# Window attention on eight cores: every product on four array corners, v rearranged inside SBUF, PSUM as one ring of bank pairs

### What does this kernel compute?

```python
h = roll(group_norm(x, groups=32), (-4, -4), axis=(1, 2))
x_inp = h.reshape(nw, 64, 64)                 # nw windows of 64 tokens, 64 channels
q = (x_inp @ Wq).reshape(nw, 8, 64, 64) * 64 ** -0.5
k, v = split(x_inp @ Wkv)                     # both .reshape(nw, 8, 64, 64)
sim = einsum('bhid,bhjd->bhij', q, k) + pos_emb
attn = softmax(sim, axis=-1)
o = einsum('bhij,bhjd->bhid', attn, v).reshape(nw, 64, 512)
y = x + roll((o @ Wo + bo).reshape(b, h, w, 64), (4, 4), axis=(1, 2))
```

### What does the change do?

The projections use x and the weights as fp16 high and low parts on 64 partitions for each set, in three products (high-high, low-high, high-low). All products but the transposes and v's projection are 64x64 and go over four corners of the array, v's over two halves of its rows. v is kept in fp32, and one SBUF-to-SBUF DMA for each window and slice puts it where the weighing wants it. The weighing is fp32, one product for each corner. The output product runs once a step instead of once a tile. PSUM is one ring of four pairs of banks, used in one fixed order by everything, and each use waits until the pair's former content has been read. x_in has three buffers instead of two.

```diff
-        ring = [pb(f"ring{i}", [P, 512], F32) for i in range(RING)]
-        s_ps = [pb(f"s_ps{i}", [P, HEADS, L], F32) for i in range(WIN)]
-        pt_ps = pb("pt_ps", [P, HALF, P], F32)
-        o_ps = pb("o_ps", [P, HALF, SETS, L], F32)
+        ring = [[pb(f"ring{i}_{j}", [P, 512]) for j in range(2)] for i in range(PAIRS)]
...
+PARTS = ((0, 0), (1, 0), (0, 1))
+CORNERS = ((0, 0), (1, 1), (0, 1), (1, 0))
+        def wait_banks(eng, use):
+            wait(eng, free_of(use), 2 * (use_of[use] // PAIRS))
...
+                for piece in range(first, last):
+                    w, s = divmod(piece, SLICES)
+                    turned = v_turned[piece % V_FLYING]
+                    wait(sp, turned, 16 * ((V_PIECES * step + piece) // V_FLYING))
+                    to = w * L + s * UNIT_TOK
+                    sp.dma_start(v_sb[to:to + UNIT_TOK, step % 2].rearrange("p h a b d -> p h (a b d)"),
+                                 v_tok[w * L:(w + 1) * L, step % 2, s].rearrange("p a b d -> p (a b d)"))
...
+                pool.tensor_tensor(xs[:, step % 2, 1], xn[:, :], xs[:, step % 2, 0], ALU.subtract)
...
+                nc.scalar.activation(pt_sb[:, half * HALF:(half + 1) * HALF, :],
+                                     banks_of(use)[half][:, :].rearrange("p (h i) -> p h i", h=HALF), ACT.Copy)
...
+            def project_v(use):
+                for i, (x_part, w_part) in enumerate(PARTS):
+                    for st in range(SETS):
+                        r = slice(st * C, (st + 1) * C)
+                        last = mm(banks_of(use)[st][:, :],
+                                  xs[r, step % 2, x_part, SIDE + tile * P:SIDE + (tile + 1) * P],
+                                  w_qkv[r, w_part, 2 * INNER:3 * INNER], start=i == 0, stop=i == len(PARTS) - 1)
+            def project_qk(use):
+                for s in range(2):
+                    col = (INNER if kind == "k" else 0) + (2 * n + s) * DH
+                    for i, (x_part, w_part) in enumerate(PARTS):
+                        for st, w in CORNERS:
+                            r = slice(st * C, (st + 1) * C)
+                            last = mm(banks_of(use)[st][w * DH:(w + 1) * DH, s * SET_TOK:(s + 1) * SET_TOK],
+                                      w_qkv[r, w_part, col:col + DH],
+                                      xs[r, step % 2, x_part, w * SET_TOK:(w + 1) * SET_TOK],
+                                      start=i == 0, stop=i == len(PARTS) - 1)
+            def scores(slot):
+                for h in range(HEADS):
+                    for w, st in CORNERS:
+                        r = slice(w * DH, (w + 1) * DH)
+                        last = mm(banks_of(use)[w][st * L:(st + 1) * L, h * L:(h + 1) * L],
+                                  q_sb[r, step % 2, st, tile, h, :], k_sb[r, step % 2, st, tile, h, :],
+                                  start=True, stop=True)
+            def weigh(slot):
+                    for w, st in CORNERS:
+                        r = slice(w * L, (w + 1) * L)
+                        last = mm(banks_of(use)[w][st * DH:(st + 1) * DH, h * L:(h + 1) * L],
+                                  v_sb[r, step % 2, h, tile, st, :], pt_sb[r, h, st * L:(st + 1) * L],
+                                  start=True, stop=True)
+            def output(step):
+                for s in range(SLICES):
+                    for st, w in CORNERS:
+                        r = slice(st * DH, (st + 1) * DH)
+                        last = mm(banks_of(use)[st][w * C:(w + 1) * C, 0:SET_TOK], w_out[r, s, :],
+                                  o_sb[r, step % 2, s, w].rearrange("p a h t -> p (a h t)"),
+                                  start=s == 0, stop=s == SLICES - 1)
+            for step in range(STEPS + 1):
+                slot = TILES * step
+                project(part_ahead(step, 0))
+                scores(slot)
+                project(part_ahead(step, 1))
+                weigh(slot - 3)
+                project(part_ahead(step, 2))
+                transposes(slot - 2)
+                project(part_ahead(step, 3))
+                scores(slot + 1)
+                project(part_ahead(step, 4))
+                weigh(slot - 2)
+                project(part_ahead(step, 5))
+                transposes(slot - 1)
+                project(part_ahead(step, 6))
+                project(part_ahead(step, 7))
+                scores(slot + 2)
+                weigh(slot - 1)
+                project(part_ahead(step, 8))
+                project(part_ahead(step, 9))
+                project(part_ahead(step, 10))
+                transposes(slot)
+                output(step - 1)
```

More of the change, by code:

```diff
@@ L17 @@
 from contextlib import ExitStack
+import itertools
 import numpy as np
@@ L71 @@
[L71 to L97, removed]
@@ L100, in x_ahead @@
-def x_ahead(slot, steps):
-    step = slot // TILES + 2
-    return step if slot >= 0 and step < steps else None
-def ring_uses(steps):
[L108 to L117, removed]
@@ L120, in build, with parts, tile @@
-def build(nc, x_ch, x_out, wq, wkv, wo, bo, pos, out):
+SET_TOK = TILES * L
+SIDE = WIN * SET_TOK
+STEP_X = 2 * SIDE
+PAIRS = 4
+V_PIECES = WIN * SLICES
+V_FLYING = 4
+PARTS = ((0, 0), (1, 0), (0, 1))
+CORNERS = ((0, 0), (1, 1), (0, 1), (1, 0))
+AHEAD = (("v", 0), ("v", 1), ("q", 0), ("k", 0), ("v", 2), ("q", 1), ("k", 1), ("k", 2), ("q", 2), ("q", 3), ("k", 3))
+LAST_PART = {"v": 2, "q": 3, "k": 3}
+def ring_uses(steps):
+    uses = [(kind, 0, n) for kind, n in AHEAD]
+    def parts(step, first, last):
+        if step + 1 < steps:
+            uses.extend((kind, step + 1, n) for kind, n in AHEAD[first:last])
+    def tile(kind, slot):
+        if 0 <= slot < TILES * steps:
+            uses.append((kind, slot))
+    for step in range(steps + 1):
+        slot = TILES * step
+        parts(step, 0, 1)
+        tile("s", slot)
+        parts(step, 1, 2)
+        tile("o", slot - 3)
+        parts(step, 2, 3)
+        tile("t", slot - 2)
+        parts(step, 3, 4)
+        tile("s", slot + 1)
+        parts(step, 4, 5)
+        tile("o", slot - 2)
+        parts(step, 5, 6)
+        tile("t", slot - 1)
+        parts(step, 6, 8)
+        tile("s", slot + 2)
+        tile("o", slot - 1)
+        parts(step, 8, 11)
+        tile("t", slot)
+        if step >= 1:
+            uses.append(("out", step - 1))
+    fills = itertools.accumulate(2 if use[0] == "t" else 1 for use in uses)
+    return {use: number for number, use in enumerate(uses)}, dict(zip(uses, fills))
@@ new lines, in build @@
+        pos_raw = sb("pos_raw", [P, HEADS, L])
+        pos_up = sb("pos_up", [P, HEADS, L])
+        bo_sb = sb("bo_sb", [P, 1])
+        in_group = sb("in_group", [P, GROUPS])
+        stats = sb("stats", [P, STATS, 6])
+        gn_own = sb("gn_own", [P, 2])
+        gn_tab = sb("gn_tab", [P, 2])
+        gn_dev = sb("gn_dev", [P, 1])
+        gn_sq = sb("gn_sq", [P, 1])
+        gn_v = sb("gn_v", [P, 1])
+        gn_s = sb("gn_s", [P, 1])
+        x_in = sb("x_in", [P, XBUF, STEP_X])
+        xn = sb("xn", [P, STEP_X])
@@ L255, in wait, with banks_of, wait_filled, wait_read @@
                 eng.wait_ge(semaphore, value)
-        def bank_of(use):
-            return ring[use_of[use] % RING]
+        def banks_of(use):
+            return ring[use_of[use] % PAIRS]
         def free_of(use):
[L261 to L273, removed]
+            return ring_free[use_of[use] % PAIRS]
+        def wait_filled(eng, use, but=0):
+            wait(eng, ring_filled, fills_of[use] - but)
+        def wait_banks(eng, use):
+            wait(eng, free_of(use), 2 * (use_of[use] // PAIRS))
+        def wait_read(eng, use, banks=2):
+            wait(eng, free_of(use), 2 * (use_of[use] // PAIRS) + banks)
+        def wait_turned(eng, steps):
+            for turned in v_turned:
+                wait(eng, turned, 16 * steps * V_PIECES // V_FLYING)
         def of_pair(slot, half):
@@ L280, in is_slot, with part_ahead, head_rows, by_slice_of @@
             return 0 <= slot < SLOTS
[L282 to L307, removed]
-        OUT_LOADS = WIN * (S_UP + 1)
+        def part_ahead(step, which):
+            kind, n = AHEAD[which]
+            return (kind, step + 1, n) if step + 1 < STEPS else None
+        def head_rows(tensor, step, st, n):
+            return tensor[:, step % 2, st].rearrange("p a h (s t) -> p s (a h) t", t=UNIT_TOK)[:, 2 * n:2 * n + 2]
+        def by_slice_of(bank):
+            return bank[:, 0:2 * SET_TOK].rearrange("p (s u t) -> p s u t", s=2, t=UNIT_TOK)
+        OUT_LOADS = SETS + WIN
         block = ctx.enter_context(nc.Block())
@@ L314, in _, with load_x @@
         def _(sp):
-            def load_x(step):
-                for copy in range(2):
-                    sp.dma_start(x_in[copy * C:(copy + 1) * C, step % XBUF],
-                                 x_ch[0:C, step * STEP_COLS:(step + 1) * STEP_COLS]).then_inc(
-                                     xin_loaded[step % XBUF], 16)
```

(274 more changed lines are left out.)

490 lines of the change are left out of this document (133 added, 357 removed).

### What does the profiler show before the change?

How to read it: one execution, slowest core, us unless ns; L and a number is a source line. 1 busy time by engine, 2 the same in 40 slices (tenths; PEclk the granted TensorE clock), 3 DMA queues, 4 the chain that set the end, 5 groups by cost and what they waited for, 6 DMA issues and landing times.

```text
span 715.1 us, 28556 instructions; the slowest of 8 cores (704.0 to 715.1 us)
## 1 busy us (share of the span) xinstructions
PE 643.3 (90%) x11628; PEld 466.9 (65%) x11628; DVE 570.8 (80%) x1062; ACT 548.8 (77%) x1226; POOL 541.8 (76%) x529
## 2 busy tenths in 40 slices
PE   0058999999998999999999999999999999999974
PEld 0024677777776776776777777777767767777864
DVE  6857887897797897897897897897777887897962
ACT  1047788878977878878878878878869869878763
POOL 3004989879877878878878879878869879788860
PEclk9999999999999999999999999999999999999998
DMA  8956988888888888788889888887878797887883
GB/s 239 314 126 141 185 165 178 180 187 174 169 177 176 185 184 175 167 179 180 171 176 194 189 180 184 164 194 160 175 169 182 160 187 176 173 186 154 165 148 72
DMA packets 363105, 125.84 MB, mean 176 GB/s; under 512 B 304992, under 2 KB 348000, under 8 KB 362976
## 3 DMA queue, kind: packets, MB, share of 16 engines
q1 hardware_dynamic: 361248, 122.72, 79.9%
q10 hardware_dynamic: 1728, 1.31, 0.8%
HBM read 62.65 MB, written 42.47 MB: 147 GB/s over the span
## 4 chain that ended last, share of the span: by engine, by line
PE 52%; DMA 23%; SPq 11%; ACT 6%; DVE 5%; issue 3%; ACTq 0%; DVEq 0%
PE s_ps L837 13%; PE ring L809 12%; DMA o_sb<-o_move 9%; DMA v_bd<-v_parts 9%; PE o_ps L864 9%; PE ring L878 7%; PE pt_ps L848 6%; PE ring L803 6%; DMA k_sb<-x_ch 4%; SPq L346 4%; SPq L336 2%; SPq L317 2%; DVE k_sb L682 2%; ACT o_sb L586 1%; DVE stats L629 1%
## 5 line engine op out<-in xcount | busy, mean ns | idle before, releaser
L430 POOL TENSOR_TENSOR v_sb<-v_wide,v_sb 128x512 f16<-128x512 f32 x138 | 160.8, 1165 | 35.7 <-ACT v_sb L533 35.7
L837 PEld LDWEIGHTS s_ps<-k_sb,q_sb 64*64 64x64 f32 x4608 | 145.6, 134 | 51.7 <-issue 50.9
L735 DVE SCALAR_TENSOR_TENSOR pt_lo<-pt_ps,pt_hi 128x512 f16<-128x512 f32 x144 | 97.1, 675 | 101.5 <-ACT pt_hi L573 101.3
L809 PE MATMUL ring<-xs,w_qkv 128*64 128x384 f16 x1536 | 173.4, 333 | 2.7 <-ACT v_sb L533 1.2
L466 POOL TENSOR_TENSOR probs<-e_sb,row_inv 128x512 f32<-128x512 f32 x144 | 150.4, 1044 | 21.0 <-DVE row_inv L728 21.0
L837 PE MATMUL s_ps<-k_sb,q_sb 64*64 64x64 f32 x4608 | 165.3, 221 | 0.2 <-DVE k_sb L682 0.2
L682 DVE COPY k_sb<-ring 128x384 f32<-128x384 f32 x192 | 159.4, 856 | 3.2 <-PE ring L809 3.2
L448 POOL TENSOR_TENSOR e_in<-s_pos,row_max 128x512 f32<-128x512 f32 x144 | 150.3, 1044 | 3.0 <-DVE row_max L711 3.0
L573 ACT ACTIVATE pt_hi<-pt_ps 128x512 f16<-128x512 f32 x144 | 87.2, 605 | 81.3 <-PE pt_ps L848 81.3
L864 PEld LDWEIGHTS o_ps<-pt_hi,v_bd 128*128 128x128 f16 x2304 | 112.8, 98 | 25.6 <-issue 21.3
L864 PE MATMUL o_ps<-pt_hi,v_bd 128*128 128x64 f16 x2304 | 125.1, 193 | 4.8 <-ACT o_move L589 4.8
(11 more groups left out here) (50 smaller groups left out, 697.9 us busy)
## 6 DMA issues: line engine op xcount, KB each, us to landing
v_parts<-v_sb SPq DMA_DIRECT2D x144, 256.0 KB, 4.4
v_bd<-v_parts SPq DMA_DIRECT2D x144, 256.0 KB, 5.9
o_sb<-o_move SPq DMA_DIRECT2D x144, 128.0 KB, 3.5
k_sb<-x_ch SPq DMA_DIRECT2D x18, 512.0 KB, 8.9
x_in<-x_ch SPq DMA_DIRECT2D x48, 192.0 KB, 4.8
res<-x_out SPq DMA_DIRECT2D x24, 192.0 KB, 4.4
out<-y_sb SPq DMA_DIRECT2D x24, 192.0 KB, 4.2
w_f<-wkv ACTq DMA_DIRECT2D x2, 256.0 KB, 11.0
```

The costliest lines, as they stand in the source:

```text
L430: pool.tensor_tensor(v_sb[:, tile, SETS + st, :], v_wide[:, number % 2, :], v_sb[:, tile, st, :], ALU.subtract).then_inc(v_low_made, 1)
L809: last = mm(bank[st * DH:(st + 1) * DH, 0:STEP_TOK], w_qkv[:, part, col:col + DH], xs[:, step % 2, st, :], start=part == 0, stop=part == 1)
L837: last = mm(s_ps[w][r, h, :], q_sb[r, step % 2, key:key + L], k_sb[r, step % 2, key:key + L], start=True, stop=True)
```

### What were the times without the change?

| | us |
|---|---|
| median of three runs | 723.22 (722.58 to 725.68) |
| the profiled execution | 716.91 |
| its span, slowest core | 715.1 |
| TensorE busy | 643.3 (90%) |
| VectorE busy | 570.8 (80%) |
| ScalarE busy | 548.8 (77%) |
| GpSimd busy | 541.8 (76%) |
| mean busy share of the DMA engines on the main queue | 79.9% |

### What did the forecast say?

TensorE was taken to bound each step: 21.0 us of work, 23 us with waits. 24 such steps plus 67 us make a 619 us span, about 630 us with run overhead and a longer start; 8 in 10 between 585 and 700.

### What happened to the run time?

Change in run time: +5.6%.

The changed kernel took 765.95 us (762.39 to 768.97), against 724.45 us for the kernel before on the same chip: a ratio of 1.056, 95% interval 1.051 to 1.061. It is slower by over 5%, and the time lies outside the forecast range. The profiled execution of the changed kernel took 762.39 us, its span is 760.6 us.

The account below looks back on a forecast made before the run.

Parts of the forecast that it names:

- Four corners run side by side where two did: TensorE's 64x64 products: four at once instead of two, halving a score pass from 34 ns; scores 3.3 us a step.
- The sum of TensorE's work: TensorE per step: scores 3.3, weighing 3.3, q/k 5.4, v 2.4, transposes 3.5, output 3.1 us, together 21.0 us.
- the slower case of the prediction: TensorE: corners sharing rows or columns run two at a time; step 36 us, kernel about 930 us; slower overall given 0.11.
- The floor of 30 ns a pass: Scores and weighing on TensorE: if no load and product takes under 30 ns, 5.8 us each and a 26 us step.
- TensorE still sets the step: Middle of the kernel: ScalarE falls from about 23 to some 18 to 20 us a step, so TensorE remains the limit.
- the 2 us of waits that stood in the sum: TensorE per step: some waits on the ring of four pairs, taking the 21.0 us of work to 23 us.
- A step of 23 us, 630 us in all: Whole kernel: 24 steps of 23 us plus 67 us start and end, 619 us span, about 630 us run time.
- the reads of the ring that the prediction had in mind: PSUM ring of four pairs: every product waits for reads by ScalarE or VectorE in strict order; some waits expected.
- Two readings of the trace: Runs lie 6 to 8 us above the span; the change removes the probabilities' fp16 split from VectorE and GpSimd.
- The rival: Follow-up explanation: four-corner products themselves hold the granted clock at 0.86 to 0.90 and the time above 700 us; no chance given.

### Why was the prediction wrong?

The main cause: the second half of x stands in the DMA queue behind eight of the sixteen moves of v. VectorE waits 112 of 400 us for it (8 us a step), TensorE idles behind VectorE through the shared PSUM ring, and its granted clock then falls to 0.50 for some microseconds. With nothing changed but that half of x issued ahead of the moves, the kernel took 631.75 us, 0.890 of the kernel before (0.884 to 0.896) on the chip of that run, where the change as made took 765.95 us, 1.056 (1.051 to 1.061).

Point by point:

- "Four corners run side by side where two did": this held. A score pass (one 64x64 product) fell from 34 to 17 ns. The sum of TensorE's work, put at 21.0 us a step, measured 19.9 us busy with x issued early and 19.2 us without the moves of v. The Trainium skill, "TensorEngine Tiling (Array Packing)", section "Key Properties", says that tiles load weights and multiply in parallel; by that rule the slower case of the prediction, corners that do not overlap and a step of 36 us, would not come, and the pass time bears it out. The floor of 30 ns a pass that the prediction feared is not there: 17 ns were measured.
- "TensorE still sets the step": this is the step that failed. The prediction read that DMA work was removed, and that ScalarE and the others fell below TensorE, and never asked in which order the one queue issues what is left. The moves of v cannot start before the last weighing of a step frees their buffer, four in flight take 9.3 us for eight, and the load behind them is needed almost at once. TensorE was idle for 8.1 us a step, against the 2 us of waits that stood in the sum: 6.1 us behind this load, and most of the rest in stops for late instructions. The DMA engines' mean busy share, 48% instead of 80%, gave no sign of it.
- "A step of 23 us, 630 us in all": as the change was made, a step took 29.8 us. With x early it was 23.2 us and the kernel took 631.75 us, but that this meets the forecast is in part luck. The work was put too high (21.0 us, measured 19.9) and the waits too low (2 us, measured 3.3), and these waits were not those for the reads of the ring that the prediction had in mind: nearly all of them (42 of 42.5 us in 300) are time in which TensorE waited for nothing that the trace names, and all its longer stops end with the arrival of instructions. The chip of that run was also the quicker one (711.09 us for the kernel before, instead of 724.45); 0.890 of 724.45 us would be 645 us.
- Two readings of the trace were off and decided nothing. The runs of the kernel before lie 7.5 to 10.6 us above the span of 715.1 us, not 6 to 8, and the profiled execution itself only 1.8 us. GpSimd was said to lose the fp16 split of the probabilities, which ScalarE and VectorE made; what it lost is the low part of v, 160.8 us.
- The granted clock was left out. Eight transposes took 1.94 us right after the stall and 1.02 us later, and TensorE's busy time is 21.7 us a step instead of 19.9 with the stall removed: 1.8 us a step are the price of the idle time in clock. The rival, that four corners hold the clock at 0.84 themselves, falls, since with all products kept and x early it was 0.96 (and 1.00 without the moves, where the weighing multiplies zeros).
- The strongest case for slower was named as corners that do not overlap, at 930 us. The kernel became slower by another way, which the prediction did not have.

The moves of v have a second cost that the prediction did not have either. Without them the kernel took 571.56 us, 60 us less than with x early. Allowing eight in flight instead of four made it worse, 743.61 us against 631.75 with x early, with stops of more than 8 us in TensorE's work for which the program has no wait. Each of the 1,003 such stops of over 1 us in the traces ends 1.2 to 2.1 us after a packet of TensorE's instructions has landed, so TensorE waits for instructions. The longest was 2.5 us without the moves, 4.9 with four in flight and x early, and 10.0 with eight; why the packets start late beside the moves was not tried by itself.

### What carries over to other kernels?

Before forecasting a gain from less data movement, walk through the one queue that issues it: write beside each transfer what it waits for and when its user needs it, and look for a free one behind a blocked one. A load that could go out at any time belongs ahead of transfers that wait for the end of a stage. More transfers in flight is no sure cure: here the load that mattered took 10.0 us to land instead of 5.5, and TensorE stood longer for its instructions. A stop in the middle of products that wait for nothing is worth holding against the instruction queue's packets.

### What did the runs show of the hardware?

- Four 64x64 fp32 corners ran at 17 ns a pass, weight load and product, against 34 ns on two. The Trainium skill, "TensorE: Matmul & The Clock Gate", section "Wait — 56ns, not 53.3ns?", says that the distance from start to start of matmuls never drops below about 25 ns, however few the columns; 64 passes in 1.09 us on four corners are below that, and the measurement decides.
- With eight 96 KB moves from 64 to 8 partitions in flight instead of four, a 192 KB load took 10.0 us to land instead of 5.5 us, and with no such moves 3.3 us.
- TensorE's instructions come in packets, one for every 127 products here, and dense products can outrun them. With eight moves in flight TensorE stood still for 8.3 us in the middle of products that wait for nothing; a packet landed at 423.46 us and it went on at 424.96.
- TensorE lost 67 of 300 us without a wait that the trace names with eight moves in flight and x early (in the execution of 769.88 us), 42 with four, 29 without the moves, and none before the change, when it issued 5,385 products in 300 us instead of 8,819.
